# Row numbers turned into byte offsets once, and one tile of every fourth chunk fetched row by row

## The chip, the cores and the metric

The kernel runs on one core of a Trainium2 chip. The metric is the device time of one execution, in microseconds. The core has five engines that run side by side, each with its own list of instructions, and that meet at semaphores: TensorE (PE; its weight loads are PEld), VectorE (DVE), ScalarE (ACT), GpSimd (POOL) and SyncE (SP). SyncE, ScalarE and GpSimd also start DMA transfers; an engine name with a q (SPq, ACTq) stands for the sequencer of the engine, which runs register instructions and starts transfers between the engine's own instructions.

## The reference

One layer of a graph network, 6250 nodes of 128 features and 200000 edges of 64 features, sorted by their target node:

```python
h = relu(layernorm(x))
msg_in = concat([h[src], h[dst], e])                     # 320 columns for each edge
messages = silu(msg_in @ w1 + b1) @ w2 + b2
messages = messages * sigmoid(msg_in @ wg + bg)
agg = segment_sum(messages, dst) / max(degree, 1)
out = x + silu(concat([h, agg]) @ wu + bu)
```

## The kernel before

The products with w1 and wg are taken once for each node and not for each edge. The kernel computes two tables in device memory, `src_table` and `dst_table`, each 6250 rows of 256 fp32 (1024 bytes: 128 columns for w1 and 128 for wg). This first part ends some 80 us after the start.

Then come the edges, in 196 chunks of 1024. A chunk is 8 tiles of 128 edges, and it is worked off in two halves of 4 tiles; there are 391 halves (`HALVES`), since the last chunk is cut. For each half p:

- GpSimd fetches the source rows: one indirect gather (line 740) for each tile, 128 rows of `src_table` each, into a ring of four chunks (`gath`, `RING`). The gathers of the first four chunks are issued at once; each later half waits until VectorE has added the rows of the half four chunks before it.
- TensorE multiplies the edge features and a window of 64 target rows with a 0/1 matrix (`z_products`, line 982).
- VectorE adds the gathered rows to that (`z_add`, line 866). ScalarE takes the sigmoid (`sigmoids`, line 793). VectorE multiplies (`a_mul`, line 879), which makes a silu of the first 128 columns.
- TensorE transposes (line 995), ScalarE copies the result out of PSUM (`transposed`, line 785), TensorE multiplies with w2 (line 1003), VectorE applies the gate (line 889), and TensorE sums the messages over the edges of a target (line 1015).

The order on ScalarE is written out (lines 804 to 811): copy of half p-1, some row fetches, sigmoid of half p, some row fetches. Its buffers are doubled, by p % 2.

Row fetches are the second way to get source rows. One tile of some chunks, the last of the second half, isn't gathered: its 128 rows come by 128 single DMAs, 64 issued by ScalarE and 64 by SyncE (`fetch_rows`, lines 662 to 673). These chunks are 9, 14, 19, ..., one in `SPAN` = 5, and there are `DIRECTS` = 38 of them; `direct_share` spreads the 64 rows of an engine over the steps of five chunks. ScalarE has 20 such places in five chunks (two in each half, `some_rows(p, 0)` ahead of the sigmoid and `some_rows(p, 1)` behind it), SyncE has 5, each behind the three transfers that load a chunk's edges (lines 686 to 691). With every 16th row an engine loads 16 row numbers from SBUF into its registers (line 669), and each DMA addresses `src_table` by such a register (line 672). VectorE adds a directly fetched tile by an add of its own (line 871), behind the add of the other three.

SyncE loads the edges of chunk c when TensorE has done the products of chunk c-2. After the last half a short update (some 30 us) makes the output.

Of the kernel before, what the change touches and what calls it, by code (L numbers as in the profile page):

```python
# [4 lines left out]
N, E, D, ED = 6250, 200000, 128, 64  # L5
P = 128
# [4 lines left out]
REPEATED = CHUNKS * CHUNK - E  # L11
RING = 4
HALVES = 2 * CHUNKS - 1
SPAN = 5
DIRECTS = CHUNKS // SPAN - 1
ENGINE_ROWS = P // 2
WINDOW = 64
# [14 lines left out]
OWN_LATE = {80 + 8 * k: OWN_EARLY + k for k in range(QUADS - OWN_EARLY)}  # L32
BASES = 16
DEGREES = [0, 2, 6, QUADS]
assert HALF * P <= REPEATED


# [8 lines left out]
def direct_chunk(j):  # L46

    return SPAN * j + 2 * SPAN - 1

# [36 lines left out]
def direct_share(step, steps):  # L86

    return range(ENGINE_ROWS * step // steps, ENGINE_ROWS * (step + 1) // steps)


def gnn_program(nc, x, src_cols, src_direct, dst_rows, dst_cols, dst_first, e_ch, w_z, w_sq, biases, out):
    fp32, bf16, i32, u16 = mybir.dt.float32, mybir.dt.bfloat16, mybir.dt.int32, mybir.dt.uint16
    ALU = mybir.AluOpType
    ACT = mybir.ActivationFunctionType
    AX = mybir.AxisListType.X
    ds = bass.ds

    src_table = nc.dram_tensor("src_table", [N, 2 * D], fp32, kind="Internal").ap()
    dst_table = nc.dram_tensor("dst_table", [N, 2 * D], fp32, kind="Internal").ap()
    e_rows = e_ch.rearrange("c f n -> (c f) n")  # L100

    ctx = ExitStack()
    with ctx:
        def sb(name, shape, dt=fp32):
            return ctx.enter_context(nc.sbuf_tensor(name, shape, dt))
# [4 lines left out]
        def sem(name):  # L110
            return ctx.enter_context(nc.semaphore(name))
# [50 lines left out]
        count = [sb(f"count{k}", [P, WINDOW]) for k in range(2)]  # L162
        gdst = sb("gdst", [P, TILES], i32)
        direct_idx = sb("direct_idx", [P, 64], i32)
        direct = [sb(f"direct{k}", [P, 2 * D]) for k in range(2)]

        iota_i = act_T[0][:, 0:WIDE].bitcast(i32)
# [16 lines left out]
        dcol_in = sem("dcol_in")  # L184
        idx_in = sem("idx_in")
        direct_idx_in = sem("direct_idx_in")
        pool_chain = sem("pool_chain")
        made = sem("made")
        prepared = sem("prepared")
# [171 lines left out]
        def nodes_dve(dve):  # L361
            def moments(g):
                a, b = STATS[g], STATS[g + 1]
                for t in range(a, b):
                    if t % QUAD == 0:
                        dve.wait_ge(x_in[t // QUAD], 16)
                    last = nc.vector.bn_stats(bn[:, t, :], xs[:, t, :])
                last.then_inc(bn_done, 1)

            def variance(g):  # L370

                a, b = STATS[g], STATS[g + 1]
                even, odd = bn[:, a:b, 1], bn[:, a:b, 4]
                mean, var, scr = stat[:, 0, a:b], stat[:, 1, a:b], stat[:, 3, a:b]
                dve.wait_ge(bn_done, g + 1)
                nc.vector.tensor_tensor(mean, even, odd, ALU.add)
                nc.vector.tensor_tensor(var, bn[:, a:b, 2], bn[:, a:b, 5], ALU.add)
                dve_link(dve, nc.vector.tensor_tensor(scr, even, odd, ALU.subtract))
                nc.vector.tensor_scalar(mean, mean, 0.5, None, ALU.mult)
                nc.vector.tensor_scalar(var, var, 1.0 / D, EPS, ALU.mult, ALU.add)  # L380
                dve_link(dve, nc.vector.scalar_tensor_tensor(scr, scr, 0.25, scr, ALU.mult, ALU.mult))
                nc.vector.tensor_tensor(var, var, scr, ALU.add).then_inc(var_done, 1)

            def normalise(g):
                a, b = STATS[g], STATS[g + 1]
                dve.wait_ge(dev_done, g + 1)
                dve_link(dve, nc.vector.reciprocal(stat[:, 2, a:b], stat[:, 2, a:b]))
                for q in range(a // QUAD, -(-b // QUAD)):
                    if q >= 4:
                        dve.wait_ge(h_tr, q - 3)  # L390
                    for t in quad_tiles(q):
                        last = nc.vector.tensor_scalar(normed[q % 4][:, t % QUAD, :], xs[:, t, :], stat[:, 0, t:t + 1],
                                                       stat[:, 2, t:t + 1], ALU.subtract, ALU.mult)
                    last.then_inc(normed_done, 1)

            for g in range(len(STATS) - 1):
                moments(g)
                variance(g)
                normalise(g)
            bases(dve)  # L400

            dve.wait_ge(edge_w_in, W_EDGE)
            split_biases(dve)
            relative(dve)
            check_windows(dve)
            mark_repeated(dve)
            dve.wait_ge(h_tr, QUADS)
            for q in range(QUADS):
                tiles = len(quad_tiles(q))
                dve.wait_ge(tab_dst, q + 1)  # L410
                if q >= 4:
                    dve.wait_ge(dst_stored[q % 4], 16 * (q // 4))
                nc.vector.tensor_tensor(stage_dst[q % 4][:, 0:tiles * 2 * D].rearrange("p (t c) -> p t c", t=tiles),
                                        zp[(QUADS + q) % 2][:, 0:tiles * 2 * D].rearrange("p (t c) -> p t c", t=tiles),
                                        b_all[:, 0:2, :].rearrange("p k d -> p (k d)").unsqueeze(1)
                                        .to_broadcast([P, tiles, 2 * D]),
                                        ALU.add).then_inc(staged_dst, 1)
                if q == FLAG_AT:
                    dve.wait_ge(outside_sum, 1)
                    nc.vector.tensor_copy(flag_i[:, :], sp_[0:1, 0:1]).then_inc(flag_done, 1)  # L420
# [159 lines left out]
        def update_pe(pe):  # L580
            pe.wait_ge(edges_done, 1)
            def degrees(g):

                if g >= 2:
                    pe.wait_ge(share_done, g - 1)
                for t in range(QUAD * DEGREES[g], min(QUAD * DEGREES[g + 1], NTILES)):
                    n0, o = node_start(t), (t - QUAD * DEGREES[g]) * SPARE
                    last = nc.tensor.transpose((fixed, sp_)[g % 2][:, o:o + SPARE], sums[0:SPARE, 1, n0:n0 + P],
# [70 lines left out]
            for k in range(4):  # L659
                sp.wait_ge(out_stored[k], 16 * len(range(k, QUADS, 4)))  # L660

        def fetch_rows(eng, kind, row0, j, rows, nodes):


            if rows.start == 0 and j >= 2:
                eng.wait_ge(z_sum, 2 * direct_chunk(j - 2) + 2)
            for r in range(row0 + rows.start, row0 + rows.stop):
                if r % 16 == 0:
                    _, nodes[:] = nc.values_load_multi_w_load_instructions(  # L669
                        direct_idx[2 * j + r // 64:2 * j + r // 64 + 1, r % 64:r % 64 + 16], engines=(kind,), min_val=0,  # L670
                        max_val=N - 1, skip_runtime_bounds_check_because="indices of rows of x")
                eng.dma_start(direct[j % 2][r:r + 1, :], src_table[ds(nodes[r % 16], 1), :]) \  # L672
                    .then_inc(direct_in[j % 8], 16)

        def window_bases(c, kind):
# [5 lines left out]
        with nc.Block() as block:  # L681

            @block.sync
            def _(sp):
# [8 lines left out]
                def windowed():  # L693
                    def load(c):
                        sp.wait_ge(z_done, 2 * c - 2)
                        load_edges(c, c % 2)
                        load_window(bases_[c % BASES], c % 2)

                    all_stored(sp, src_stored)
                    nodes = []  # L700
                    for c in range(CHUNKS):
                        if c % BASES == 0:
                            bases_ = window_bases(c, mybir.EngineType.SP)
                        if c == 0:
                            all_stored(sp, dst_stored)
                        if c < 2:
                            load_window(bases_[c], c)
                            continue
                        load(c)
                        j, step = (c + 2) // SPAN - 1, (c + 2) % SPAN  # L710
                        if 0 <= j < DIRECTS:
                            fetch_rows(sp, mybir.EngineType.SP, 0, j, direct_share(step, SPAN), nodes)

                def general():
                    all_stored(sp, dst_stored)
# [14 lines left out]
                load_edge_weights(sp)  # L730
                store_tables(sp)
                sp.wait_ge(based, 2)
                sp.wait_ge(direct_idx_in, 16)
                branches(sp, general, windowed)
                store_out(sp)

# [41 lines left out]
            def _(act):  # L778
                def windowed():
# [16 lines left out]
                    def some_rows(p, part):  # L796
                        j, step = p // (2 * SPAN), 2 * (p % (2 * SPAN)) + part
                        if j < DIRECTS:
                            fetch_rows(act, mybir.EngineType.Activation, ENGINE_ROWS, j, direct_share(step, 4 * SPAN),
                                       nodes)  # L800

                    act.wait_ge(direct_idx_in, 16)
                    nodes = []
                    for p in range(HALVES):
                        if p > 0:
                            transposed(p - 1)
# [293 lines left out]
```

## Time and profile before

| | us |
|---|---|
| three runs | 1999.48, 2006.31, 2009.2 (median 2006.31) |
| the profiled execution | 2008.77 |
| its span, from the first instruction to the last | 2006.7 |

Busy time of the engines in that span: TensorE 1815.2 us (90%), its weight loads 1628.6 us (81%), VectorE 1527.9 us (76%), GpSimd 1463.0 us (73%), ScalarE 679.4 us (34%). Register instructions and the issue of DMAs don't count as busy time, so GpSimd's pauses between gathers and ScalarE's row fetches don't show in these shares. The mean granted clock of TensorE is 0.981 of full speed.

In a row of a wait or of a group, "A <- B" says that A waited for B. A tile's name stands for all its buffers. Times in a timeline are microseconds from the start of the span.

### The profile page before, as it was taken

How to read it: one execution, taken by the hardware profiler on the slowest of the kernel's cores; microseconds unless marked ns; L12 is line 12 of the kernel's file. 1: busy time of each engine (PE TensorE's matmuls, PEld its weight loads, DVE VectorE, ACT ScalarE, POOL GpSimd, SP SyncE). 2: the span in 40 equal slices, each digit the busy share in tenths (PEclk: the TensorE clock that was granted, in tenths of full speed). 3: DMA queues.
4: the chain of work that ended last, by engine and by line, in shares of the span. 5: the costliest groups of instructions: out<-in, count | busy, mean ns of one | idle time of the engine just before them, and what ended most of it. 6: DMA issues, size and time to landing. Idle time of an engine off the chain costs nothing.

```text
span 2006.7 us, 48976 instructions
## 1 busy us (share of the span) xinstructions
PE 1815.2 (90%) x12255; PEld 1628.6 (81%) x12255; DVE 1527.9 (76%) x2425; ACT 679.4 (34%) x846; POOL 1463.0 (73%) x1552
## 2 busy tenths in 40 slices
PE   7899999998889899999898899888998998998997
PEld 6788888788788888888787788777887887887886
DVE  7588887777667788887777787777787777777775
ACT  4333333333333333333333333333333333333332
POOL 0677777777777777777777777777777777777774
PEclk9999999999989999999999999999999999999998
DMA  8766666666666667766666666666666666666663
GB/s 260 240 178 172 177 176 172 168 168 167 168 156 167 167 172 178 175 173 177 169 169 168 167 169 173 171 170 168 168 168 168 169 176 169 169 168 168 167 169 95
DMA packets 157555, 345.59 MB, mean 172 GB/s; under 512 B 39670, under 2 KB 82996, under 8 KB 157268
## 3 DMA queue, kind: packets, MB, share of 16 engines
q0 software_dynamic: 73200, 199.98, 38.4%
q1 hardware_dynamic: 77876, 139.15, 26.2%
q10 hardware_dynamic: 6192, 3.29, 0.7%
q8 instruction: 100, 1.64, 0.3%
q14 instruction: 187, 1.53, 0.3%
HBM read 326.26 MB, written 16.00 MB: 171 GB/s over the span
## 4 chain that ended last, share of the span: by engine, by line
PE 29%; POOL 27%; issue 13%; DMA 12%; DVE 10%; ACTq 4%; ACT 4%; SPq 1%; POOLq 0%; DVEq 0%
POOL gath L740 26%; PE zp L982 11%; DMA gath<-src_table,idx 10%; PE mp L1003 6%; PE sum_p L1015 5%; DVE zp L866 4%; PE mp L995 4%; ACTq L672 3%; ACT sig L793 3%; DVE acts L879 2%; DVE lhs L841 2%; PE mp L441 2%; PE zp L447 1%; ACTq L669 1%; DVE msgs L889 1%
## 5 line engine op out<-in xcount | busy, mean ns | idle before, releaser
L740 POOL DMA_INDIRECT gath<-src_table,idx x1525 | 1445.2, 948 | 516.5 <-issue 442.4
L982 PE MATMUL zp<-rhs,lhs 128*128 128x256 f32 x3126 | 748.1, 383 | 5.4 <-DMA rhs<-dst_table 5.4
L982 PEld LDWEIGHTS zp<-rhs,lhs 128*128 128x128 f32 x3126 | 571.5, 193 | 68.4 <-DMA rhs<-dst_table 5.5
L866 DVE TENSOR_TENSOR zp<-zp,gath 128x1024 f32<-128x1024 f32 (+1 forms) x391 | 470.8, 1204 | 176.3 <-DMA gath<-src_table,idx 120.3
L793 ACT ACTIVATE sig<-zp 128x1024 f32<-128x1024 f32 x391 | 400.5, 1024 | 482.2 <-issue 226.6
L785 ACT COPY aT<-mp 128x512 f32<-128x512 f32 x391 | 229.0, 586 | 754.4 <-PE mp L995 742.7
L1003 PEld LDWEIGHTS mp<-w_square,aT 128*128 128x128 f32 x3126 | 422.5, 196 | 10.7
L1003 PE MATMUL mp<-w_square,aT 128*128 128x128 f32 x3126 | 421.5, 279 | 0.0
L1015 PE MATMUL sum_p<-hot,msgs 128*128 128x64 f32 x3126 | 397.4, 271 | 0.6 <-DVE msgs L889 0.6
L995 PE MATMUL mp<-ident,acts 128*128 128x128 f32 x1563 | 248.3, 282 | 157.1 <-DVE acts L879 156.4
L1015 PEld LDWEIGHTS sum_p<-hot,msgs 128*128 128x128 f32 x3126 | 385.1, 194 | 0.8 <-DVE msgs L889 0.8
L995 PEld LDWEIGHTS mp<-ident,acts 128*128 128x128 f32 x1563 | 177.1, 141 | 252.0 <-DVE acts L879 232.9
L879 DVE TENSOR_TENSOR acts<-zp,sig 128x512 f32<-128x512 f32 x391 | 267.3, 684 | 94.4 <-ACT sig L793 93.0
L889 DVE TENSOR_TENSOR msgs<-mp,sig 128x512 f32<-128x512 f32 x391 | 270.4, 691 | 67.3 <-PE mp L1003 60.3
L841 DVE TENSOR_SCALAR_CACHE_REDUCE lhs<-lhs,own_node 64x1024 f32<-64x1024 uint16 x196 | 250.6, 1279 | 10.1 <-issue 3.7
L848 DVE TENSOR_TENSOR hot<-fixed,drel 128x512 f32<-128x512 f32 x196 | 135.6, 692 | 87.8 <-PE sum_p L1019 82.5
L441 PE MATMUL mp<-b_parts,ones_bf 128*128 128x512 bf16 (+1 forms) x404 | 157.6, 390 | 4.1 <-ACT aT L785 2.0
L1019 PE MATMUL sum_p<-count,ones 128*128 128x64 f32 x392 | 76.9, 278 | 0.0
L1019 PEld LDWEIGHTS sum_p<-count,ones 128*128 128x128 f32 x392 | 60.5, 195 | 0.0
L441 PEld LDWEIGHTS mp<-b_parts,ones_bf 128*128 128x128 bf16 x404 | 50.0, 124 | 9.8 <-ACT aT L785 8.5
L898 DVE TENSOR_TENSOR sums<-sums,sum_p 128x128 f32 x196 | 54.5, 278 | 3.1 <-PE sum_p L1019 3.1
L447 PE MATMUL zp<-w_node,hT 128*128 128x256 f32 x196 | 47.3, 394 | 6.5 <-ACT hT L340 4.2
(88 smaller groups left out, 342.6 us busy)
## 6 DMA issues: line engine op xcount, KB each, us to landing
lhs<-in_dst_rows SPq DMA_DIRECT2D x196, 256.0 KB
lhs<-in_e_ch SPq DMA_DIRECT2D x196, 256.0 KB
direct<-src_table ACTq DMA_DIRECT2D x2432, 1.0 KB
direct<-src_table SPq DMA_DIRECT2D x2432, 1.0 KB
gath<-src_table,idx POOLq DMA_INDIRECT x1525
rhs<-dst_table SPq DMA_DIRECT2D x196, 64.0 KB
src_table<-gath SPq DMA_DIRECT2D x12, 512.0 KB, 3.9
dst_table<-sig SPq DMA_DIRECT2D x6, 512.0 KB, 5.5
```

Source lines behind the costliest of these rows:

```text
L441: nc.tensor.matmul(to, ones_bf[:, :], b_parts[:, which, 0:width // D, :].rearrange("p t d -> p (t d)"), start=True, stop=True, skip_group_ ...
L740: return pool.indirect_dma_start(out=to, out_offset=None, in_=table[:, :], in_offset=bass.IndirectOffsetOnAxis(ap=index, axis=0))
L785: nc.scalar.copy(act_T[p % 2][:, 0:w], mp[p % 2][:, 0:w]).then_inc(aT_done, 1)
L793: nc.scalar.activation(flat(sig[p % 2])[:, 0:w], zp[p % 2][:, 0:w], ACT.Sigmoid) \
L841: nc.vector.tensor_scalar(lhs[k][WINDOW:P, :], dst_row[k].bitcast(u16)[:, 0::2], own_node[WINDOW:P, c:c + 1], None, ALU.is_equal, ALU.add, ...
L866: last = nc.vector.tensor_tensor(z[:, 0:n, :], z[:, 0:n, :], gath[c % RING][:, tiles[0]:tiles[0] + n, :], ALU.add)
L879: nc.vector.tensor_tensor(act_in[b][:, 0:n, :], zp[b][:, :].rearrange("p (t c) -> p t c", t=HALF)[:, 0:n, 0:D], sig[b][:, 0:n, 0:D], ALU.m ...
L889: nc.vector.tensor_tensor(msg[b][:, 0:n, :], mp[b][:, :].rearrange("p (t c) -> p t c", t=HALF)[:, 0:n, :], sig[b][:, 0:n, D:2 * D], ALU.mu ...
L982: last = nc.tensor.matmul(zp[b][:, i * 2 * D:(i + 1) * 2 * D], lhs[c % 2][:, t * P:(t + 1) * P], rhs[c % 2][:, :], start=(i % 2 == 0), sto ...
L995: last = nc.tensor.transpose(mp[b][:, i * P:(i + 1) * P], act_in[b][:, i, :], ident[:, :])
L1003: last = nc.tensor.matmul(mp[b][:, i * D:(i + 1) * D], act_T[b][:, i * P:(i + 1) * P], w2_sb, start=False, stop=True, skip_group_check=True)
L1015: last = nc.tensor.matmul(sp_[:, 0:WINDOW], msg[b][:, i, :], hot[c % 2][:, t, :], start=(p % 2 == 0 and i == 0), stop=True, skip_group_che ...
```

## The change

Three things change together. VectorE multiplies the row numbers by 1024 once, into a new tile `direct_at`, after it has made the window bases; ScalarE and SyncE wait for that (`direct_up`) and no longer for the load of the numbers. The row DMAs address the table as one flat array of bytes, by these offsets. And `SPAN` goes from 5 to 4: the chunks with a directly fetched tile are now 7, 11, 15, ..., 195, 48 of them, and the last one is the last chunk. The ranges follow from `SPAN`: SyncE has 4 steps of 16 rows, ScalarE 16 places of 4 rows.

```diff
@@ -11,7 +11,7 @@
 REPEATED = CHUNKS * CHUNK - E
 RING = 4
 HALVES = 2 * CHUNKS - 1
-SPAN = 5
+SPAN = 4
 DIRECTS = CHUNKS // SPAN - 1
 ENGINE_ROWS = P // 2
 WINDOW = 64
@@ -32,6 +32,7 @@
 OWN_LATE = {80 + 8 * k: OWN_EARLY + k for k in range(QUADS - OWN_EARLY)}
 BASES = 16
 DEGREES = [0, 2, 6, QUADS]
+ROW_BYTES = 2 * D * 4
 assert HALF * P <= REPEATED
 
 
@@ -90,6 +91,7 @@
 
 def gnn_program(nc, x, src_cols, src_direct, dst_rows, dst_cols, dst_first, e_ch, w_z, w_sq, biases, out):
     fp32, bf16, i32, u16 = mybir.dt.float32, mybir.dt.bfloat16, mybir.dt.int32, mybir.dt.uint16
+    u8 = mybir.dt.uint8
     ALU = mybir.AluOpType
     ACT = mybir.ActivationFunctionType
     AX = mybir.AxisListType.X
@@ -97,6 +99,7 @@
 
     src_table = nc.dram_tensor("src_table", [N, 2 * D], fp32, kind="Internal").ap()
     dst_table = nc.dram_tensor("dst_table", [N, 2 * D], fp32, kind="Internal").ap()
+    src_bytes = src_table.bitcast(u8).rearrange("n b -> (n b)")
     e_rows = e_ch.rearrange("c f n -> (c f) n")
 
     ctx = ExitStack()
@@ -162,6 +165,7 @@
         count = [sb(f"count{k}", [P, WINDOW]) for k in range(2)]
         gdst = sb("gdst", [P, TILES], i32)
         direct_idx = sb("direct_idx", [P, 64], i32)
+        direct_at = sb("direct_at", [P, 64], i32)
         direct = [sb(f"direct{k}", [P, 2 * D]) for k in range(2)]
 
         iota_i = act_T[0][:, 0:WIDE].bitcast(i32)
@@ -184,6 +188,7 @@
         dcol_in = sem("dcol_in")
         idx_in = sem("idx_in")
         direct_idx_in = sem("direct_idx_in")
+        direct_up = sem("direct_up")
         pool_chain = sem("pool_chain")
         made = sem("made")
         prepared = sem("prepared")
@@ -399,6 +404,9 @@
                 normalise(g)
             bases(dve)
 
+            dve.wait_ge(direct_idx_in, 16)
+            nc.vector.tensor_scalar(direct_at[0:DIRECTS * P // 64, :], direct_idx[0:DIRECTS * P // 64, :], float(ROW_BYTES),
+                                    None, ALU.mult).then_inc(direct_up, 1)
             dve.wait_ge(edge_w_in, W_EDGE)
             split_biases(dve)
             relative(dve)
@@ -659,17 +667,17 @@
             for k in range(4):
                 sp.wait_ge(out_stored[k], 16 * len(range(k, QUADS, 4)))
 
-        def fetch_rows(eng, kind, row0, j, rows, nodes):
+        def fetch_rows(eng, kind, row0, j, rows, at):
 
 
             if rows.start == 0 and j >= 2:
                 eng.wait_ge(z_sum, 2 * direct_chunk(j - 2) + 2)
             for r in range(row0 + rows.start, row0 + rows.stop):
                 if r % 16 == 0:
-                    _, nodes[:] = nc.values_load_multi_w_load_instructions(
-                        direct_idx[2 * j + r // 64:2 * j + r // 64 + 1, r % 64:r % 64 + 16], engines=(kind,), min_val=0,
-                        max_val=N - 1, skip_runtime_bounds_check_because="indices of rows of x")
-                eng.dma_start(direct[j % 2][r:r + 1, :], src_table[ds(nodes[r % 16], 1), :]) \
+                    _, at[:] = nc.values_load_multi_w_load_instructions(
+                        direct_at[2 * j + r // 64:2 * j + r // 64 + 1, r % 64:r % 64 + 16], engines=(kind,), min_val=0,
+                        max_val=(N - 1) * ROW_BYTES, skip_runtime_bounds_check_because="indices of rows of x")
+                eng.dma_start(direct[j % 2][r:r + 1, :].bitcast(u8), src_bytes[ds(at[r % 16], ROW_BYTES)].unsqueeze(0)) \
                     .then_inc(direct_in[j % 8], 16)
 
         def window_bases(c, kind):
@@ -697,7 +705,7 @@
                         load_window(bases_[c % BASES], c % 2)
 
                     all_stored(sp, src_stored)
-                    nodes = []
+                    at = []
                     for c in range(CHUNKS):
                         if c % BASES == 0:
                             bases_ = window_bases(c, mybir.EngineType.SP)
@@ -709,7 +717,7 @@
                         load(c)
                         j, step = (c + 2) // SPAN - 1, (c + 2) % SPAN
                         if 0 <= j < DIRECTS:
-                            fetch_rows(sp, mybir.EngineType.SP, 0, j, direct_share(step, SPAN), nodes)
+                            fetch_rows(sp, mybir.EngineType.SP, 0, j, direct_share(step, SPAN), at)
 
                 def general():
                     all_stored(sp, dst_stored)
@@ -730,7 +738,7 @@
                 load_edge_weights(sp)
                 store_tables(sp)
                 sp.wait_ge(based, 2)
-                sp.wait_ge(direct_idx_in, 16)
+                sp.wait_ge(direct_up, 1)
                 branches(sp, general, windowed)
                 store_out(sp)
 
@@ -797,10 +805,10 @@
                         j, step = p // (2 * SPAN), 2 * (p % (2 * SPAN)) + part
                         if j < DIRECTS:
                             fetch_rows(act, mybir.EngineType.Activation, ENGINE_ROWS, j, direct_share(step, 4 * SPAN),
-                                       nodes)
-
-                    act.wait_ge(direct_idx_in, 16)
-                    nodes = []
+                                       at)
+
+                    act.wait_ge(direct_up, 1)
+                    at = []
                     for p in range(HALVES):
                         if p > 0:
                             transposed(p - 1)
```

## Rows read from the trace of the kernel before

**Rows 1.** the first line of the page: span and instructions.

```profile
span 2006.7 us, 48976 instructions
```

**Rows 2.** line 740, gathers: ns min/median/max, first and last start us.

```profile
L740 POOL DMA_INDIRECT gath<-src_table,idx x1525: 942/949/1134, 54.9 to 1964.1; - x191
```

**Rows 3.** line 785 by stretch: length, busy us (xcount), granted clock, DMA, GB/s.

```profile
93.00:316.00 223.00, 29.06 (x50) 1.00 0.67 175
...
412.00:690.00 278.00, 31.06 (x53) 0.95 0.64 165
...
950.00:1950.00 1000.00, 120.14 (x205) 0.99 0.66 170
```

**Rows 4.** waits from 93 to 316 us: us in total, times, longest us.

```profile
DVE zp L866 <- PE zp L982: 8.9, 36, 0.4
```

**Rows 5.** waits from 950 to 1950 us.

```profile
DVE zp L866 <- DMA gath<-src_table,idx: 104.6, 92, 2.6
```

**Rows 6.** timeline of ScalarE: start, us, engine, line, operation [idle before <-releaser].

```profile
199.37 0.59 ACT L785 COPY aT<-mp 128x512 f32<-128x512 f32 x1 [1.89 <-PE mp L995]
200.73 1.25 ACTq L672 DMA_DIRECT2D direct<-src_table  x3
202.10 1.02 ACT L793 ACTIVATE sig<-zp 128x1024 f32<-128x1024 f32 x1 [2.15 <-issue]
...
204.60 0.59 ACT L785 COPY aT<-mp 128x512 f32<-128x512 f32 x1 [1.47 <-PE mp L995]
204.73 1.02 ACTq L672 DMA_DIRECT2D direct<-src_table  x3
...
208.76 0.59 ACT L785 COPY aT<-mp 128x512 f32<-128x512 f32 x1 [1.86 <-PE mp L995]
...
210.51 1.02 ACT L793 ACTIVATE sig<-zp 128x1024 f32<-128x1024 f32 x1 [1.16 <-DVE zp L866]
211.94 1.25 ACTq L672 DMA_DIRECT2D direct<-src_table  x3
213.29 0.59 ACT L785 COPY aT<-mp 128x512 f32<-128x512 f32 x1 [1.75 <-PE mp L995]
...
217.41 0.59 ACT L785 COPY aT<-mp 128x512 f32<-128x512 f32 x1 [1.82 <-PE mp L995]
...
221.75 0.59 ACT L785 COPY aT<-mp 128x512 f32<-128x512 f32 x1 [2.03 <-PE mp L995]
...
226.98 0.59 ACT L785 COPY aT<-mp 128x512 f32<-128x512 f32 x1 [1.47 <-PE mp L995]
...
231.31 0.59 ACT L785 COPY aT<-mp 128x512 f32<-128x512 f32 x1 [1.63 <-PE mp L995]
```

**Rows 7.** line 669, the loads of row numbers into ScalarE's registers.

```profile
L669 ACTq TENSOR_LOAD <-direct_idx x152: 1031/1222/1327, 83.4 to 1908.1; - x152
```

**Rows 8.** line 672, ScalarE's single-row fetches.

```profile
L672 ACTq FUSED_REGOPS  x2432: 37/37/48, 84.4 to 1919.7; - x188
L672 ACTq MOVE direct<-src_table x2432: 29/29/38, 84.5 to 1919.8; - x188
L672 ACTq DMA_DIRECT2D direct<-src_table x2432: 234/235/631, 84.6 to 1919.8; - x188
```

**Rows 9.** line 898, VectorE's window add.

```profile
L898 DVEq FUSED_REGOPS  x196: 46/46/46, 102.1 to 1977.9; - x196
```

**Rows 10.** line 785, ScalarE's copies: first and last.

```profile
L785 ACT COPY aT<-mp x391: 479/586/589, 92.8 to 1974.3; 128x512 f32<-128x512 f32 x195, 128x384 f32<-128x384 f32 x1
```

**Rows 11.** timeline of SyncE, one chunk.

```profile
1016.44 0.48 SPq L686 DMA_DIRECT2D lhs<-in_dst_rows  x1
...
1018.44 6.53 SPq L672 DMA_DIRECT2D direct<-src_table  x13
```

**Rows 12.** line 278, a VectorE operation on 196 columns of int32.

```profile
L278 DVE TENSOR_SCALAR base_f<-first_i x1: 257/257/257, 40.5 to 40.5; 128x196 f32<-128x196 int32 x1
```

**Rows 13.** line 871, VectorE's add of a directly fetched tile.

```profile
L871 DVE TENSOR_TENSOR zp<-zp,direct x38: 422/423/423, 172.8 to 1965.0; 128x256 f32<-128x256 f32 x38
```

## The prediction

> **What bounds the kernel now.** I read four views: the view of the gather line, the waits of two stretches, the windows of ScalarE's copies, and the timeline of ScalarE.
>
> The page gives a span of 2006.7 us [rows 1]. The profiled execution took 2008.77 us, 2.1 us more than its span and 2.5 us more than the median of the three runs, 2006.31. The sum is made against the profiled execution, and 2.5 us are taken off at the end.
>
> GpSimd issues 1525 gathers, the first at 54.9 us, the last at 1964.1 us [rows 2]: (1964.1 - 54.9) / 1524 = 1.253 us each. A gather lasts 0.949 us, the rest is the pause to the next, and the gathers never stop. Five chunks (ten halves) hold 39 of them now: 48.86 us, or 4.886 us for a half.
>
> What uses the rows runs at its own pace. From 93 to 316 us, 50 of ScalarE's copies, one for each half, fall in 223 us: 4.46 us for a half. From 950 to 1950 us it is 205 in 1000 us: 4.878 us, GpSimd's own pace [rows 3]. The waits say the same. In the first stretch VectorE's add of the rows waits for TensorE's products and never for a gather; in the second it waits 92 times, 104.6 us in all, for a gather [rows 4, 5]. So GpSimd starts about four chunks ahead, the other engines catch up, and from then on GpSimd's gathers set the pace. It has the lead to lose because the others are 0.4 us a half faster.
>
> Why 4.46? The timeline of ScalarE in the early stretch [rows 6] shows copies at 199.37, 204.60, 208.76, 213.29, 217.41, 221.75, 226.98 and 231.31: halves of 5.23, 4.16, 4.53, 4.12, 4.34, 5.23 and 4.33 us. The two of 5.23 are those where ScalarE loads 16 row numbers into registers **between the copy and the sigmoid**: the first row DMA comes 1.36 us after the copy (200.73) and not 0.13 us (204.73), and the sigmoid starts at 202.10, 2.73 us after the copy, with "issue" as its releaser. The load takes 1.22 us [rows 7]. In such a half copy, register load, row DMAs, sigmoid, VectorE's product and TensorE's transposes run one after the other, so it gets longer by all that ScalarE's sequencer does. A half with the load behind the sigmoid (210.51, the rows at 211.94) costs little: 4.53 us. The others are set by TensorE, at 4.12 to 4.34 us.
>
> **The change part by part.**
>
> *Ten gathers fewer.* DIRECTS goes from 38 to 48, so 10 x 1.253 = 12.5 us less of GpSimd [rows 2]. Four chunks then hold 31 gathers: 38.83 us, or 4.854 us a half. Taken alone the last gather and all behind it come 12.5 us earlier.
>
> *Each row DMA gets cheaper.* Today a row is a FUSED_REGOPS (37 ns), a MOVE (29 ns) and the DMA (235 ns) [rows 8]. Three in a row take 1.02 us from the first DMA's start to the last one's end [rows 6], so the pitch is (1.02 - 0.235) / 2 = 0.392 us; 0.301 us are the three instructions, and 0.03 us lies behind each. FUSED_REGOPS turns a row number into an address. VectorE's window add, which addresses by a register without a DMA, has a FUSED_REGOPS too [rows 9], so this belongs to the arithmetic and the MOVE, I take it, to the DMA. With byte offsets I take FUSED_REGOPS away and leave the MOVE: 0.067 us less, 0.325 us a row. The bounds are nothing saved (0.392 us) and the MOVE gone as well (0.126 us less, 0.266 us).
>
> *More rows.* Each of ScalarE and SyncE issues 48 x 64 = 3072 rows, not 2432, and 48 x 4 = 192 register loads, not 152. In ScalarE 64 rows now spread over 16 places, two in each half: four rows each, where 3, 3, 3, 3, 4 alternated over 20 places. A load comes with every 16 rows, so with every fourth place, and since there are two places in a half, **every load now stands ahead of a sigmoid, in the first half of every chunk**. Before, a load fell ahead of the sigmoid twice in ten halves and behind it twice.
>
> The half with the load, from the 5.23 us measured: three rows lose 0.067 us each and a fourth is added: 5.23 - 0.20 + 0.325 = 5.35 us. The other half has four rows of 0.325 us, 1.30 us, against the 1.02 to 1.4 us that fit now, so it stays at the 4.33 us that follows such a half (226.98 to 231.31). Together 9.69 us for a chunk, or 4.845 us a half. By the bounds of a row the chunk is 9.45 us (0.266) to 9.95 us (0.392).
>
> That is the result that decides: **the consumers' own pace rises from 4.46 to about 4.845 us, and meets GpSimd's new 4.854 us**. They can no longer make up what they start behind. The first copy is at 92.8 us and the last at 1974.3 us [rows 10]: 4.824 us a half on average, start included. With 4.845 us it is 390 x 4.845 = 1889.6 us after the first, 8.1 us later than now, where the gathers alone would let it be 12.5 us earlier.
>
> *What was hidden comes out.* Between 412 and 690 us the granted clock was 0.95 of full, part of the time at the lower of the two levels, 1.2 GHz, and 53 halves took 278 us, 5.25 us each [rows 3]. Against 4.46 us that is 53 x 0.79 = 42 us lost, and made up again later. With the lead gone for good, such losses stay in the time. They are between nothing (the stretch at 1.00) and, at the 0.99 of the long stretch, a fifth of 42 us for each 278 us: 57 us over the loop. TensorE stands idle about a microsecond in every first half of a chunk (5.35 us against 4.33), so I expect it to resemble the long stretch rather, but such a drop can fall into the idle time: I take 20 us.
>
> *SyncE.* It takes 16 rows and one load for every chunk. Now three loads of edges and 13 rows with one register load go from 1016.44 to 1018.44 + 6.53 = 1024.97: 8.53 us [rows 11]. Three rows more at about 0.33 us and 13 cheaper by 0.067 us: 8.65 us of 9.7. It stays ahead, at no cost; were it over 9.7 us the edge loads behind the rows would come late.
>
> *VectorE.* The one multiplication has 64 columns; the nearest row, 196 columns of int32, took 257 ns, at 40.5 us [rows 12]. It is in the order ahead of the destination table, so I add 0.2 us. Its wait for the indices is met long before. ScalarE and SyncE wait for it once, ahead of row DMAs that begin at 84.4 us [rows 8]. The second add for ten more directly fetched tiles takes 0.423 us [rows 13]: 4.2 us at most, and less by what the first add is shortened. It falls in the second half of a chunk, which TensorE sets, and I take it as nothing; uncovered it is the 4.2 us.
>
> Sum: 2006.7 + 8.1 + 20 + 0.2 = 2035.0 us of span, 2037 us as an execution, **2035 us** against the median.
>
> The Trainium skill, "DMA: Bandwidth & Descriptors", section "Issuing engines are not separate DMA queues", says that the time on the sequencer that starts a DMA is usually small beside the DMA itself. For these single rows the trace speaks against it: 0.392 us of issue for one KB, and three of them are as long as the sigmoid that they hold up. By that rule the rows' issue could be left out, and the sum would be the 12.5 us of GpSimd alone, the first rival below.
>
> **The rivals.**
>
> *A: GpSimd stays the bound, faster.* All of the 12.5 us comes through if the consumers' pace is below (1974.3 - 12.5 - 92.8) / 390 = 4.792 us, a chunk below 9.58 us. That needs a half with a load of 5.25 us, 0.1 us less than I have, so 0.025 us more saved by each of four rows. The MOVE going too, or a cheaper first row behind a load (1.25 us for three rows against 1.02 [rows 6]), would do it. Against it: a MOVE stands at each row DMA and nothing in the change names it. Time: 2006.3 - 12.5 = 1994 us.
>
> *B: the row gets no cheaper.* The arithmetic could be replaced by another register operation. Then the half with a load is 5.23 + 0.39 = 5.62 us, a chunk 9.95 us, a half 4.975 us: 390 x (4.975 - 4.824) = 59 us more, with the 20 us 2085 us. For it: other register-addressed DMAs carry the same pair. Against it: what is multiplied by one needs no operation.
>
> *C: a tie.* The pace is as I say, but the clock holds and the consumers lose nothing else: 8 us more, 2014 us, not to be told from before.
>
> **How the numbers follow.** Forecast 0.55, A 0.22, B 0.08, C 0.15. A is faster by 0.6%, C lies within 0.5%, the forecast and B are slower. A measurement of this kernel can tell about 0.5% (10 us) from no change. A that is eaten up in part goes to the middle: faster 0.21, same 0.18, slower 0.61. The range goes from A, 1990 us, to a little under B, 2080 us, which also holds the forecast with 57 us for the clock; the forecast's own range is 2016 to 2075 us.
>
> **What would show it.** Right: no FUSED_REGOPS at the row DMAs, a pitch near 0.325 us, halves of a chunk that alternate near 5.35 and 4.33 us from the start to the end, few waits of VectorE for gathers, and GpSimd held back by VectorE's adds (its gathers no longer at 1.253 us each). Wrong: gathers that still follow one another without a stop to the end and z additions that wait for them, as from 950 us now (A); a register operation in place of the old one (B); or halves with a load that are much shorter than 5.35 us, which would upset the term that decides.

## The result, and the profile after

The changed kernel takes 2059.18 us (median of four runs, 2059.05 to 2061.62), the kernel before 2005.85 us in the same comparison: a ratio of 1.0277, with a 95% interval of 1.0261 to 1.0292. It is 53 us slower. The profiled execution took 2059.19 us, its span is 2057.4 us; the sum of the prediction was 2035.0 us of span, so 22.4 us are missing from it.

The page of the changed kernel: its first line, the shares of the chain of waits by engine, and the group of the sigmoid (busy us and mean ns; idle time ahead of it and what ended most of it). The lines of `kernel.py` stand eight further down than before, in the rows below: copy 793 for 785, sigmoid 801 for 793, gathers 748 for 740, row DMAs 680 for 672, register load 677 for 669. "Issue" stands for time in which an engine waited for nothing that the profile shows.

```profile
span 2057.4 us, 46753 instructions
...
PE 56%; DVE 23%; ACT 11%; ACTq 4%; issue 4%; DMA 1%; SPq 1%; POOL 1%; POOLq 0%; DVEq 0%
...
L801 ACT ACTIVATE sig<-zp 128x1024 f32<-128x1024 f32 x391 | 399.9, 1023 | 635.4 <-DVE msgs L897 432.4
```

GpSimd holds 1% of the chain that ended last. In the kernel before it was 27%:

```profile
PE 29%; POOL 27%; issue 13%; DMA 12%; DVE 10%; ACTq 4%; ACT 4%; SPq 1%; POOLq 0%; DVEq 0%
```

The row of the sigmoid looks like an answer, "the sigmoid waits for VectorE's gate", and is none, as experiment 2 shows.

The lines of the gathers (with what they waited for) and of ScalarE's row DMAs, in answer to [rows 2, 8]:

```profile
L748 POOL DMA_INDIRECT gath<-src_table,idx x1515: 940/946/1132, 52.3 to 1992.2; - x190
  DVE zp L874: 57.9, 96
  DVE zp L879: 9.5, 19
...
L680 ACTq MOVE direct<-src_table x3072: 29/29/37, 84.4 to 1992.1; - x192
L680 ACTq DMA_DIRECT2D direct<-src_table x3072: 234/235/560, 84.4 to 1992.2; - x192
```

There are ten gathers fewer, and they no longer follow one another without a stop: (1992.2 - 52.3) / 1514 = 1.281 us each, with 67 us of waits for VectorE to free a buffer. At the row DMAs FUSED_REGOPS is gone and MOVE has stayed.

The windows of ScalarE's copies (line 793; length, busy us and count, granted clock, DMA share, GB/s), in answer to [rows 3]:

```profile
200.00:450.00 250.00, 30.43 (x52) 1.00 0.67 171
480.00:720.00 240.00, 24.58 (x42) 0.95 0.57 147
900.00:1900.00 1000.00, 119.96 (x205) 1.00 0.67 169
```

Early it is 250 / 52 = 4.81 us a half and late 4.88 us: one pace, with nothing being caught up any more. Between 480 and 720 us it is 5.71 us.

ScalarE's timeline of one chunk (start, length; in brackets the idle time before and its releaser), in answer to [rows 6]:

```profile
1003.01 0.58 ACT L793 COPY aT<-mp 128x512 f32<-128x512 f32 x1 [1.47 <-PE mp L1003]
1003.08 1.37 ACTq L680 DMA_DIRECT2D direct<-src_table  x4
1004.57 1.02 ACT L801 ACTIVATE sig<-zp 128x1024 f32<-128x1024 f32 x1 [0.97 <-issue]
1004.64 1.21 ACTq L680 DMA_DIRECT2D direct<-src_table  x4
1007.34 0.58 ACT L793 COPY aT<-mp 128x512 f32<-128x512 f32 x1 [1.75 <-PE mp L1003]
1008.64 1.46 ACTq L680 DMA_DIRECT2D direct<-src_table  x4
1010.22 1.02 ACT L801 ACTIVATE sig<-zp 128x1024 f32<-128x1024 f32 x1 [2.30 <-DVE msgs L897]
1010.30 1.21 ACTq L680 DMA_DIRECT2D direct<-src_table  x4
1012.72 0.59 ACT L793 COPY aT<-mp 128x512 f32<-128x512 f32 x1 [1.47 <-PE mp L1003]
```

Copy to copy it is 4.33 and 5.38 us. In the longer half the row DMAs begin 1.30 us after the copy's start and not 0.07 us: the register load (median 1.214 us) lies between, and the sigmoid comes 2.88 us after the copy instead of 1.56 us. Over the whole loop the medians are 4.34 and 5.41 us.

### The profile page after: what moved, and what is told of

Read it like the earlier page. It is cut to its first block, busy times and chain, and to the rows that moved or that the text cites. A ratio compares the mean times of both kernels' runs of the same rounds, so it can differ in the third digit from the quotient of the medians.

```text
span 2057.4 us, 46753 instructions
## 1 busy us (share of the span) xinstructions
PE 1796.5 (87%) x12255; PEld 1614.1 (78%) x12255; DVE 1529.0 (74%) x2436; ACT 678.8 (33%) x846; POOL 1450.2 (70%) x1542
## 4 chain that ended last, share of the span: by engine, by line
PE 56%; DVE 23%; ACT 11%; ACTq 4%; issue 4%; DMA 1%; SPq 1%; POOL 1%; POOLq 0%; DVEq 0%
PE zp L990 17%; PE sum_p L1023 14%; PE mp L1003 10%; ACT sig L801 10%; DVE lhs L849 9%; PE mp L1011 9%; DVE acts L887 7%; DVE msgs L897 5%; ACTq L680 3%; PE mp L449 2%; PE sum_p L1027 2%; ACTq L677 1%; ACT aT L793 1%; DMA dst_table<-sig 1%; PE zp L455 1%
## 5 line engine op out<-in xcount | busy, mean ns | idle before, releaser
L1011 PEld LDWEIGHTS mp<-w_square,aT 128*128 128x128 f32 x3126 | 416.2, 194 | 10.2
L1011 PE MATMUL mp<-w_square,aT 128*128 128x128 f32 x3126 | 415.9, 277 | 0.0
```

The source lines that it names most:

```text
L1011: last = nc.tensor.matmul(mp[b][:, i * D:(i + 1) * D], act_T[b][:, i * P:(i + 1) * P], w2_sb, start=False, stop=True, skip_group_check=True)
```

## Experiments

Two theories stood against each other after the result. Theory: the register load and the rows, in order between copy and sigmoid, lengthen the first half of every chunk, so the engines behind the gathers become the bound. Rival: it is the number of things, 26% more row DMAs and register loads, through GpSimd's or the DMA engines' contention or through the sequencers at large, wherever they stand. Beside these, the 20 us that the prediction had put down to the clock were in question. Each ratio is to the kernel before on the same chip, where it took 2003.71 us beside experiments 1 to 4 and 2004.23 us beside 5 to 8; the changed kernel's 2059.18 us stand beside 2005.85 us, so differences from it hold to about 2 us.

### 1. Byte offsets alone

In the changed kernel:

```
-SPAN = 4
+SPAN = 5
```

> Byte offsets alone, SPAN stays at 5. Theory (the changed kernel is slow because ScalarE's register loads and rows stand ahead of the sigmoid in every chunk, which lifts the consumers' pace above GpSimd's): 1525 gathers still set the pace at 1.253 us each, ScalarE's cheaper rows only shorten what is hidden: 2006 us, within 0.5% of before. Rival (addressing the table as bytes makes the row DMAs themselves slower): part of the 53 us shows here, 2015 us or more.

Measured: 2003.11 us, ratio 1.0001 (0.9992 to 1.001), ten runs. Cheaper rows alone move nothing, since GpSimd with its 1525 gathers is still the bound (from 950 to 1950 us VectorE waits 105 times for a gather). So the 53 us come with the tile of every fourth chunk, alone or together with the offsets.

### 2. The same rows and loads, the loads behind the sigmoid

In the changed kernel, ScalarE's places are shifted by one, so that every 16th row falls on a place behind a sigmoid:

```
-                        j, step = p // (2 * SPAN), 2 * (p % (2 * SPAN)) + part
-                        if j < DIRECTS:
+                        j, step = divmod(2 * p + part - 1, 4 * SPAN)
+                        if 0 <= j < DIRECTS:
```

> The changed kernel with ScalarE's 16 places shifted by one, so that every register load falls behind a sigmoid and none ahead of it; as many rows, loads and DMAs as before the shift. Theory: the first half of a chunk falls from 5.40 to about 4.4 us, the pace of the consumers to 4.4 us a half, below GpSimd's 4.854; the gathers bound again, ten fewer than before: 1994 us, 0.6% faster than before. Rival (the 1280 rows and 80 loads more cost time by their number, on a sequencer or in the DMA engines, wherever they stand): it stays near 2059 us.

Measured: 1992.19 us, ratio 0.9939 (0.9925 to 0.9952). Of the kernels that do the whole work it is, with that of experiment 8, the fastest, 67 us under the changed one and 11.5 us under the kernel before on that chip, with just as many row DMAs, loads and gathers as the changed kernel. Its timeline of ScalarE:

```profile
201.34 0.58 ACT L793 COPY aT<-mp 128x512 f32<-128x512 f32 x1 [1.83 <-PE mp L1003]
...
202.74 1.02 ACT L801 ACTIVATE sig<-zp 128x1024 f32<-128x1024 f32 x1 [0.82 <-DVE zp L874]
204.04 1.44 ACTq L680 DMA_DIRECT2D direct<-src_table  x4
205.83 0.58 ACT L793 COPY aT<-mp 128x512 f32<-128x512 f32 x1 [2.06 <-PE mp L1003]
...
210.17 0.58 ACT L793 COPY aT<-mp 128x512 f32<-128x512 f32 x1 [1.69 <-PE mp L1003]
```

The load now stands behind a sigmoid: the rows that follow it begin at 204.04 us, 1.30 us after that sigmoid's start, and go out while VectorE and TensorE work on what the sigmoid gave them. The halves are 4.49 and 4.34 us. The windows of its copies:

```profile
120.00:320.00 200.00, 26.33 (x45) 1.00 0.70 177
900.00:1900.00 1000.00, 120.55 (x206) 0.99 0.67 171
```

Early the pace is 200 / 45 = 4.44 us, late 1000 / 206 = 4.85 us. What sets the late pace stands in the waits from 900 to 1900 us (us in total, times, longest):

```profile
DVE zp L874 <- DMA gath<-src_table,idx: 175.7, 155, 2.6
```

and in the line of its gathers:

```profile
L748 POOL DMA_INDIRECT gath<-src_table,idx x1515: 942/946/1131, 53.3 to 1946.6; - x190
```

They follow one another at (1946.6 - 53.3) / 1514 = 1.2505 us again, and VectorE waits for them 155 times: GpSimd is the bound. The rival falls: the number is the same and the loss is gone.

It also corrects what the page of the profile seems to say. With the loads moved, the wait "sigmoid <- DVE msgs" disappears from the list of the late stretch, where the changed kernel has it 102 times with 239.7 us. It is gone early in the loop too, from 120 to 320 us, where GpSimd isn't the bound yet and the changed kernel has it 21 times with 48.8 us. By the code sigmoid p waits for the gate of half p-2; the gate that ends just ahead of it in the trace is that of p-1, for which it doesn't wait at all. What it stood behind was the register load and the rows.

### 3. Every fourth chunk alone

In the kernel before:

```
-SPAN = 5
+SPAN = 4
```

> SPAN 4 with row numbers, no byte offsets: the other part alone. Theory: a row costs 0.39 us and not 0.325 us and four of them stand ahead of the sigmoid beside the load: first halves 5.65 us and not 5.40, second halves still 4.34: 9.99 us a chunk, 50 us more than the changed kernel, 2110 us. Rival (the register operation is hidden anyway): 2059 us.

Measured: 2135.66 us, ratio 1.066 (1.0641 to 1.0679), 26 us more than expected. The halves of ScalarE are as said where it sets the pace (5.65 and 4.34 us), but something else is later. SyncE's timeline:

```profile
1006.82 0.48 SPq L686 DMA_DIRECT2D lhs<-in_dst_rows  x1
...
1010.32 6.75 SPq L672 DMA_DIRECT2D direct<-src_table  x16
1017.11 0.47 SPq L686 DMA_DIRECT2D lhs<-in_dst_rows  x1
...
1027.05 0.48 SPq L686 DMA_DIRECT2D lhs<-in_dst_rows  x1
```

and the chain of waits by engine:

```profile
SPq 48%; PE 17%; issue 16%; ACTq 5%; DVE 5%; ACT 4%; DMA 3%; POOL 1%; DVEq 0%; POOLq 0%
```

SyncE's rows end at 1017.07 us and the next chunk's edges are issued 0.04 us later: it doesn't wait here, and its chunk takes 10.29 and 9.94 us. With the address arithmetic at every row, SyncE is the bound. In the changed kernel the same stretch of SyncE ([rows 11] answered) has room:

```profile
1011.02 0.48 SPq L694 DMA_DIRECT2D lhs<-in_dst_rows  x1
...
1014.40 5.05 SPq L680 DMA_DIRECT2D direct<-src_table  x16
1020.74 0.48 SPq L694 DMA_DIRECT2D lhs<-in_dst_rows  x1
```

There the rows are done at 1019.45 us, 8.43 us after the chunk's first transfer, and 1.29 us are left.

### 4. No late blocks of the node products

The last part of the output's update has a product of each node's own row. In 7 of 13 blocks (`OWN_EARLY`) it is made ahead of the edges; the other six are made in between, one after every eighth half from p = 80 on (`OWN_LATE`), and there ScalarE has to copy the block between the copy of a half and the next sigmoid. In the changed kernel all are made early:

```
-OWN_EARLY = 7
+OWN_EARLY = QUADS
```

> The changed kernel with all 13 blocks of the nodes' own update product made ahead of the edges, none late in the loop. Theory (the losses between 480 and 720 us come from these late blocks, 4.3 to 5.0 us each in six halves, 30 us with what follows them): the loop loses them, the first part gets some 9 us longer: 2040 us. Rival, as the prediction put it (the losses come from the lower clock level): they stay, and the time is 2059 us plus the longer first part, 2068 us.

Measured: 2028.4 us, ratio to the kernel before 1.0123 (1.0108 to 1.0139), and 31 us less than the changed kernel's 2059.18. First the changed kernel's timeline around one such block, of TensorE, ScalarE and VectorE:

```profile
483.56 0.58 ACT L793 COPY aT<-mp 128x512 f32<-128x512 f32 x1 [1.47 <-PE mp L1003]
487.48 1.05 PE L510 MATMUL mp<-w_square,hT 128*128 128x128 f32 x8
488.57 0.58 ACT L363 COPY hT<-mp 128x512 f32<-128x512 f32 x1 [4.42 <-issue]
489.97 1.02 ACT L801 ACTIVATE sig<-zp 128x1024 f32<-128x1024 f32 x1 [0.82 <-issue]
491.78 0.66 PE L1003 MATMUL mp<-ident,acts 128*128 128x128 f32 x4 [3.24 <-DVE acts L887]
492.47 0.58 ACT L793 COPY aT<-mp 128x512 f32<-128x512 f32 x1 [1.47 <-PE mp L1003]
```

From copy to copy it is 8.91 us where the neighbours take 4.34. ScalarE's order puts the copy of the block (line 363) ahead of the sigmoid, and it waits 4.42 us for its product (line 510), which TensorE makes behind the other matmuls of that stretch. (The row says "issue", but the product ends at 488.53 us, 0.04 us ahead of the copy.) The sigmoid stands behind that copy, VectorE behind the sigmoid, and then TensorE stands for 3.24 us. Then the windows of the copies in experiment 4:

```profile
480.00:720.00 240.00, 29.25 (x50) 1.00 0.66 171
900.00:1900.00 1000.00, 119.94 (x205) 1.00 0.67 170
```

Where the changed kernel has 42 halves at a clock of 0.95, this one has 50 at 1.00. From the first copy to the last it is 1900.2 us against 1929.8. So the late blocks are the cause of the loss in this stretch, and the lower clock goes with them. A mean of 0.95 over 240 us is 24 us at the lower of the two levels, half of full speed. That can have cost some 12 us at the most, an estimate from this row, so the greater part of the 31 us isn't the clock; the exact split wasn't measured.

The 9 us that the longer first part was expected to cost did not show: the first copy comes at 88.9 us and not at 93.4. Between 80 and 95 us the changed kernel's TensorE has a clock of 0.66, after a stretch in which it had been idle in part (busy 7.63 of the 10 us from 70 to 80 us, against 10.00 in experiment 4), and this one 0.89. Its last part is in turn longer, 38.5 us after the last copy against 34.2, at a clock of 0.74 there against 0.85. Why the clock falls at the one place in one kernel and at the other in the other isn't settled.

### 5 and 6. Fewer gathers, before and after the change

In each kernel the gather of the first tile in the first half of a chunk is left out from the fifth chunk on, 191 in all (the expectation of 5 says 192); the add takes the rows that lie in the buffer.

```
+def issued_tiles(p):
+    c, h = half_of(p)
+    tiles = gathered_tiles(p)
+    return tiles[1:] if c >= RING and h == 0 else tiles
...
-                    for t in gathered_tiles(p):
+                    for t in issued_tiles(p):
```

> The kernel before, from the fifth chunk on without the gather of the first tile of each chunk (192 of 1525; its old rows are added). Theory: GpSimd's pace falls to 6.8 x 1.253 = 8.5 us a chunk, 4.26 us a half, below the consumers' 4.47; the consumers set the time with what they lose in the late blocks: 93 + 390 x 4.47 + 30 + 32 = 1900 us. Rival (something else, not the gathers, holds the kernel at 4.88 us a half): 2006 us.

> The changed kernel without the same 192 gathers. Theory: GpSimd is not what it waits for, and neither its queue nor the 12% of traffic that go with the gathers cost anything: 2059 us, unchanged. Rival (GpSimd's gathers or the crowded DMA engines still set the pace in it): up to 192 x 1.253 = 240 us less.

Measured: the kernel before falls to 1914.49 us (one run, 14 us above the expectation), the changed one only to 2052.25 us, ratio to the kernel before 1.0238 (1.0214 to 1.0261). The windows of the copies in experiment 5:

```profile
900.00:1850.00 950.00, 123.66 (x211) 1.00 0.66 169
```

and in experiment 6:

```profile
900.00:1900.00 1000.00, 119.54 (x204) 1.00 0.61 156
```

Without GpSimd's limit the kernel before goes on at 950 / 211 = 4.50 us a half, near the 4.46 us of its start, for the whole loop: GpSimd was its bound. The changed kernel stays at 1000 / 204 = 4.90 us. Its DMA engines are less busy (0.61 against 0.67) and GpSimd has 191 x 1.25 = 239 us less to do, and 7 us is all that comes of it: neither is its bound.

### 7. Loads behind the sigmoid, without byte offsets

In the kernel before, `SPAN = 4` and the edit of experiment 2.

> SPAN 4 with row numbers (no byte offsets) and ScalarE's loads behind the sigmoid. Theory, with what the run without byte offsets showed: ScalarE's halves fall to some 4.4 and 4.9 us, but SyncE needs about 10.1 us for the three loads, one register load and 16 rows of a chunk, and it sets the pace: 95 + 195 x 10.1 + 35 = 2100 us. Rival (ScalarE's order alone decides): 4.65 us a half, GpSimd bounds, 1994 us.

Measured: 2115.3 us, ratio 1.0552 (1.0531 to 1.0573). SyncE's timeline:

```profile
1007.79 0.48 SPq L686 DMA_DIRECT2D lhs<-in_dst_rows  x1
...
1018.05 0.48 SPq L686 DMA_DIRECT2D lhs<-in_dst_rows  x1
...
1027.94 0.48 SPq L686 DMA_DIRECT2D lhs<-in_dst_rows  x1
```

A chunk of SyncE takes 10.26 and 9.89 us, as in experiment 3: moving ScalarE's loads brings 20 us against experiment 3 and not the 67 us of experiment 2, for SyncE is still late. Of these 20 us, 12 come at the late blocks that experiment 4 explains: from 480 to 760 us SyncE waits six times for TensorE's products (us in total, times, longest), in experiment 3 and in experiment 7:

```profile
SPq L686 <- PE zp L982: 28.4, 6, 6.1
SPq L686 <- PE zp L982: 16.3, 6, 3.2
```

The other eight weren't followed. The time is 15 us above the expectation, so the bound was named and its pace taken too short.

### 8. Loads behind the sigmoid, and no late blocks

In the changed kernel, the edits of experiments 2 and 4 together.

> The changed kernel with the loads behind the sigmoid and with no late blocks in the loop. Theory: GpSimd's gathers bound the kernel with the loads behind, so what the late blocks cost is made up again, and taking them away gives nothing: 1992 us, within 0.3% of the kernel with the loads behind alone. Rival (the late blocks are paid for there too): 30 us less, 1962 us.

Measured: 1993.75 us, ratio 0.9943 (0.9922 to 0.9965), against 1992.19 us with the first edit alone. Where GpSimd is the bound, the late blocks cost nothing: ScalarE, VectorE and TensorE lose some 30 us there and make them up again.

Put together, by time in us, each with what sets the end (the kernel before took 2003.71 to 2005.85 us in the three comparisons):

| | a tile of every 5th chunk | of every 4th, loads ahead | of every 4th, loads behind |
|---|---|---|---|
| row numbers | 2005.85 (before; GpSimd) | 2135.66 (SyncE, ScalarE) | 2115.3 (SyncE) |
| byte offsets | 2003.11 (GpSimd) | 2059.18 (after; ScalarE's order) | 1992.19 (GpSimd) |

## Why the prediction was right or wrong

**What bounds the kernel before: right.** GpSimd's gathers, behind which the other engines can go at about 4.46 us a half. Experiment 5 shows that pace, 4.50 us, once the gathers are fewer.

**The row: right.** FUSED_REGOPS has gone, MOVE has stayed, and four rows take 1.21 us: (1.21 - 0.235) / 3 = 0.325 us, as worked out from [rows 6, 8].

**The register load ahead of the sigmoid: right as a mechanism, and the term that decides.** Experiment 2 takes just that away and gets 67 us back. The half with a load was put at 5.35 us and measures 5.40, the other at 4.33 and measures 4.34. Away from the late blocks a half takes 4.868 us on average instead of 4.845: 390 x 0.023 = 9.0 us of the 22.4 missing. So the pace brings 17 us where 8.1 were taken: a small difference of two large times, and half a per cent of the pace doubles it. The 5.23 us of [rows 6] were two halves early in the loop; from 900 to 1900 us the kernel before has a median of 5.25 us there, and that is part of the difference. The rest of the 0.05 us wasn't separated.

**What was hidden comes out: right that it does, wrong in its cause, and too small.** This is the step that failed. From a clock of 0.95 in [rows 3] it took the 42 us that the kernel before loses from 412 to 690 us for a drop of the clock that could come anywhere, and took 20 us for the whole loop. The row itself leaves no room for that: 0.95 over 278 us is 28 us at half of full speed, which costs some 14 us at the most, by estimate, and not 42. The waits of that stretch would have named the cause. Those of the kernel before, from 455 to 690 us:

```profile
ACT hT L358 <- PE mp L502: 21.1, 5, 4.4
```

and of the changed one, from 480 to 720 us:

```profile
ACT hT L363 <- PE mp L510: 21.3, 5, 4.4
```

Five of the six late blocks, 4.4 us at the longest, in both kernels alike (the sixth is put down to "issue"). In the kernel before, the six halves with a block take 8.47 to 10.72 us and the six behind them 5.50 to 6.71, together 90.6 us; at 4.46 us they would be 53.5, so 37 of the 42 us lie in these twelve halves. In the changed kernel the six take 53.7 us and those behind them 36.0; at 4.34 and 5.40 us they would be 26.0 and 32.4, so 31.3 us are lost, 11.3 more than the 20 taken. It is a fixed number of blocks, to be counted in the order of the instructions, and not a share of the time. Experiment 4 takes the blocks out and gets 31 us and the clock back. That the stated range still held the time is luck in this part: the 57 us in it were allowed for the clock.

**The sum.** 9.0 us of pace, 11.3 us of late blocks, 0.4 us for the first copy (93.4 us, not 93.0), 1.8 us behind the last one (34.2 us, not 32.4): 22.5 us, the whole of the 22.4 missing but for rounding.

**GpSimd: right.** It is held back by VectorE's adds, and experiment 6 shows that fewer gathers are worth 7 us. Rival A, at 1994 us, did not come; it is what experiment 2 reaches by 1992 us, when the load is out of the way. VectorE's own two terms, 0.2 us and nothing, weren't measured by themselves.

**SyncE: right for the change, not weighed for rival B.** A chunk was put at 8.65 us and takes 8.43 in the stretch shown. But rival B, the row at its old price, was given 2085 us by ScalarE's half alone, and experiment 3 is this case and takes 2136: at the old price SyncE's chunk is 10.1 us. The sentence that edge loads would come late beyond 9.7 us had the mechanism; rival B's sum left it out.

With the loads behind the sigmoid the issue is hidden and the time is that of GpSimd (1992.19 us); with the load ahead of it the same instructions are on the path, and it is 2059.18 us. So the place of the issue decides here. The Trainium skill, "DMA: Bandwidth & Descriptors", section "Issuing engines are not separate DMA queues", says that the sequencer's time to start a DMA is usually small beside the DMA itself. The prediction held the trace against that with the sigmoid's length and not with the transfer's own, so that comparison is not shown.

## What to carry to other kernels

In an order written out by hand, a register load and the DMAs that it feeds can hold up what stands behind them on that engine (here by 67 us in all), though no busy share shows them: ask of each whether it stands ahead of an instruction that others wait for, and put it behind. Before a change takes away the lead of the engines behind the bound, list the halves that they lose and make up again, by their waits, since each comes out in the time once nothing is made up. And when work is moved from the bound to two other engines, work out the length of a period for both: here a row dearer by a tenth of a microsecond would have made SyncE the bound.

## What the hardware showed

- The releaser that the profile names can be a bystander: the 239.7 us of "sigmoid <- DVE msgs" from 900 to 1900 us vanish when register loads on the sigmoid's own engine are moved.
- On ScalarE four rows behind a register load take 1.46 us and four others 1.21 us, so the first DMA behind a load costs about 0.25 us more. That stood in [rows 6] for three rows (1.25 against 1.02 us).
- The address arithmetic costs SyncE more than ScalarE: 16 rows take 6.75 and 6.39 us in experiment 3 and 5.05 us in the changed kernel, so 0.09 to 0.11 us for each of 15 rows against 0.067.
- TensorE's granted clock fell where TensorE had stood still for others: 0.95 from 480 to 720 us with the late blocks, behind one of which it stood for 3.24 us, and 1.00 in the same stretch without them. From 1994 to 1998 us of experiment 4 it was 0.50, the lower of the two levels (1.2 and 2.4 GHz), and a group of 16 matmuls (line 607) took 3.78 us there; in the changed kernel's end, at 1.00 from 2028 to 2030 us, it took 2.05 us. That is 1.84 times as long.
